# Summing the states of a selective scan by accumulating transposes, with the positions on the partitions

## The chip, the cores and the metric

The kernel runs on one core of one Trainium2 chip. The core has five engines with a queue each: TensorE (PE in the profile; its weight loads are PEld), VectorE (DVE), ScalarE (ACT), GpSimd (POOL) and SyncE (SP), which only issues transfers. The metric is device time in microseconds for one launch. Before the change the median of three runs is 468.6 us (468.32 to 469.52).

## The reference, cut to what matters

The network has two layers, each an attention-like mixer and a mixture of experts, on x of shape (4, 256, 256). The change lies in the mixer of the second layer, a selective scan (Mamba form). Its context input is convolved to u, and from u come the step sizes delta and the vectors B and C of 16 states. The tokens' layer norm, read in the layout (batch, channel, position), is the gate z.

```python
def step(state, xs):                       # one of 256 positions
    d_t, B_t, C_t, u_t = xs
    dA = jnp.exp(d_t[..., None] * A)       # 256 channels x 16 states
    state = state * dA + (d_t * u_t)[..., None] * B_t[:, None, :]
    y_t = jnp.einsum('ben,bn->be', state, C_t)   # the sum over the 16 states
    return (state, y_t)
...
y = y + D[None, :, None] * u
y = y * jax.nn.silu(z)
return jnp.swapaxes(y, 1, 2)               # added to x as rows of positions
```

## The kernel before, in words

The whole program is written by hand, one instruction stream for each engine, with semaphores between them. Four spans matter here.

From 0 to 92 us: attention, gating of the first expert layer, convolution, step sizes. From 92 to 290 us: the scan and the first expert layer, interleaved. From 290 to 308 us: the end of the scan's mixer, and the layer norm after it. From there to the end: the second expert layer, with its routing through memory.

**The scan.** The 4 sequences are taken in 2 halves of 2 (`HALF` = 512 positions), and each half has 16 states, so there are 32 steps `s` (`step_of` gives the half and the state n). A tile of a step is 128 partitions (channels) by `EC` = 2 channel groups by 512 positions. TensorE spreads row n of B and of C over all partitions (`spread`, L538; three PSUM banks `bc_v`, 0 to 2). ScalarE makes the decays (`decay`, L834). VectorE forms the drive (`drive`, L1118), runs the scan instruction (`scan`, L1126) and multiplies the states with C (`read`, L1133) into one of two buffers `prod`. TensorE sums over the states: `sum_states` (L547) multiplies `prod` by the identity and accumulates 16 steps into PSUM banks 3 and 4 (`ssm_y`), channels on the partitions. An fp32 matmul is issued as two instructions in the profile, so a step's two matmuls of 512 columns stand as four rows of 512 columns.

Order of one step on TensorE (`step`): the spread of C for s, the sum of s - 2, the spread of B for s + 2. `read(s)` waits until the sum of s - 2 is done, since it writes the same `prod` buffer. VectorE's own order is read(s-1), drive(s+1), then work for the second layer's weights, then scan(s).

**The experts.** Eight experts, eight slots each. A slot is the matmuls of `hidden` (L615) for expert e and of `outputs` (L628) for expert e - 1. `steps_before` sets how many scan steps stand ahead of a slot: about one step to 3.3 slots. ScalarE empties the hidden banks with the gelu (L905; two banks `hid_a`, 5 and 6), the outputs (L909) and rows turned back for storing (L914, five times). Between two experts it also makes two or three steps' decays, with a table load for each change of function.

**The end.** Once half 1 is summed, `finish` (L1140) adds D times u, `gate_states` (L1253) multiplies by silu of the tokens (`sz`, ScalarE, L953), TensorE transposes the result (L683), VectorE adds it to x (L1293) and takes the statistics of the next layer norm (L1015, then L1020). Half 0 has its `finish` at step 18 and its gating after step 31. `weight_scales` (L1071 to L1087) for the last two pairs of weights stands between these parts.

## Time and profile before

| What | Value |
|---|---|
| Median of 3 runs | 468.6 us (468.32 to 469.52) |
| The profiled execution | 468.68 us; its span 466.9 us |
| Busy: TensorE, VectorE, ScalarE, GpSimd | 295.7, 371.1, 173.2, 215.8 us |
| Mean granted TensorE clock | 0.813 of full speed |
| Read products waiting for sums | 14.4 us in 9 waits |

The span is the time from the first to the last instruction of the profiled execution; 1.8 us of its own time lie around it. In a row of a timeline, `x4` is the number of instructions merged, the second number is from the start of the first to the end of the last, and a bracket is the engine's idle time before it with what ended it. TensorE's rows overlap: a matmul's row ends later than the next one starts, so the cost of one is read from start to start.

### The profile page before, as it was taken

Reading aid. Unit: us, or ns where it says so; the run is one execution under the profiler, and the core shown is the slowest. Engines: PE = TensorE matmul, PEld = TensorE weight load, DVE = VectorE, ACT = ScalarE, POOL = GpSimd, SP = SyncE. Lnnn points to the kernel's source line nnn. Section 1 sums busy time; section 2 is a strip of 40 time slices with the busy share of each in tenths; the row PEclk is TensorE's granted clock in tenths of the full one; section 3 lists DMA queues with packets and bytes.
Section 4 is the critical chain, followed back from the end, with each engine's and each line's share of the span. In section 5 each row is a group of like instructions: output and inputs, shape, how many; then the busy total and the mean of one; then the engine's idle time right before and its main releaser. Section 6 shows DMA issues by size and latency. Waiting matters only on the chain. (4 is left out here: it accounts for less than half of the span.)

```text
span 466.9 us, 4671 instructions
## 1 busy us (share of the span) xinstructions
PE 295.7 (63%) x1467; PEld 193.1 (41%) x1470; DVE 371.1 (79%) x614; ACT 173.2 (37%) x282; POOL 215.8 (46%) x161
## 2 busy tenths in 40 slices
PE   5898994166989989899987605463910934552200
PEld 3455553024578668777763202262400712321100
DVE  0917868999999878996979969989999399999022
ACT  5443266335436644752655012131210233541200
POOL 6354262743343314233233561375076257787474
PEclk9898976559999999999999865965975878875555
DMA  7991000034035615552402030200000312111244
GB/s 179 377 306 63 29 2 0 34 119 140 1 135 181 224 48 200 204 158 91 135 24 67 0 90 1 69 0 1 0 34 34 94 31 67 58 67 47 68 131 139
DMA packets 39242, 42.60 MB, mean 91 GB/s; under 512 B 4090, under 2 KB 35890, under 8 KB 39218
## 3 DMA queue, kind: packets, MB, share of 16 engines
q1 hardware_dynamic: 37170, 37.06, 24.4%
q0 software_dynamic: 2048, 5.25, 3.6%
q8 instruction: 12, 0.20, 0.2%
q14 instruction: 12, 0.10, 0.1%
HBM read 31.81 MB, written 10.49 MB: 91 GB/s over the span
## 5 line engine op out<-in xcount | busy, mean ns | idle before, releaser
L547 PE MATMUL psum<-early,identf 128*128 128x512 f32 x128 | 67.4, 652 | 16.2 <-DVE early L1133 16.2
L1126 DVE TENSOR_TENSOR_SCAN early<-early 128x1024 f32<-128x1024 f32 x27 | 61.6, 2283 | 0.0
L1133 DVE TENSOR_TENSOR early<-psum,early 128x1024 f32<-128x1024 f32 x32 | 38.8, 1213 | 15.1 <-PE psum L547 14.4
L628 PE MATMUL psum<-hT,ring 128*128 128x160 f32 x256 | 45.0, 301 | 2.6 <-ACT xdT L909 2.4
L615 PE MATMUL psum<-xdT,ring 128*128 128x160 f32 x256 | 44.7, 301 | 2.8 <-ACT hT L905 2.7
L615 PEld LDWEIGHTS psum<-xdT,ring 128*128 128x128 f32 x256 | 38.9, 190 | 9.7 <-issue 5.3
L538 PE MATMUL psum<-bc,sel 96*128 96x512 bf16 x64 | 26.2, 419 | 26.0 <-DVE early L1118 12.1
L1517 POOL TENSOR_TENSOR wqb<-wm,wsc 128x1024 bf16<-128x1024 bf16 x11 | 21.0, 1911 | 46.4 <-DVE wm L1110 38.3
L547 PEld LDWEIGHTS psum<-early,identf 128*128 128x128 f32 x128 | 26.5, 209 | 37.7 <-DVE early L1133 17.9
L1505 POOL TENSOR_TENSOR wv<-wv,wm 128x1024 f32<-128x1024 f32 x11 | 23.4, 2131 | 40.4 <-DVE wm L1104 37.6
L628 PEld LDWEIGHTS psum<-hT,ring 128*128 128x128 f32 x256 | 37.9, 190 | 4.6 <-ACT w13T L846 2.8
L1118 DVE TENSOR_TENSOR early<-psum,du 128x1024 f32<-128x1024 f32 x32 | 38.8, 1215 | 0.0
L834 ACT ACTIVATE early<-delta,aneg 128x510 f32<-128x510 f32 x54 | 34.4, 708 | 7.4 <-DVE spare L1231 7.3
L905 ACT ACTIVATE hT<-psum 128x480 f32<-128x480 f32 (+1 forms) x24 | 12.6, 526 | 52.5 <-PE psum L615 52.4
L1511 POOL TENSOR_TENSOR wm<-wv,wm 128x1024 bf16<-128x1024 f32 x11 | 23.5, 2137 | 17.4 <-issue 12.1
L1571 POOL TENSOR_TENSOR hT<-hT,xdT 128x512 f32<-128x512 f32 x12 | 15.2, 1263 | 21.4 <-DVE xdT L1436 21.4
L1500 POOL TENSOR_TENSOR wv<-wraw,wsc 128x1024 f32<-128x1024 f32 x6 | 11.5, 1910 | 29.2 <-DVE wsc L1087 29.2
L1448 DVE TENSOR_TENSOR ring<-ring 128x256 f32<-128x256 f32 x8 | 3.4, 425 | 26.6 <-DMA ring<-routed_out,dest_u 26.6
L538 PEld LDWEIGHTS psum<-bc,sel 96*128 96x128 bf16 x64 | 6.3, 99 | 43.9 <-DVE early L1133 20.6
L728 PE MATMUL psum<-early,ring 128*128 128x256 f32 x32 | 8.7, 439 | 21.1 <-DVE ring L1402 21.1
L1500 POOL TENSOR_TENSOR wv<-early,wsc 128x1024 f32<-128x1024 f32 x5 | 9.6, 1912 | 25.7 <-DVE wsc L1087 25.7
L1581 POOL DMA_INDIRECT ring<-routed_out,dest_u x16 | 15.2, 950 | 10.7 <-DMA routed_out<-erow 6.2
(260 smaller groups left out, 720.1 us busy)
## 6 DMA issues: line engine op xcount, KB each, us to landing
ring<-in_L_ffn_wi_dram SPq DMA_DIRECT2D x8, 1024.0 KB, 8.3
ring<-in_L_ffn_wo_dram SPq DMA_DIRECT2D x8, 1024.0 KB, 6.5
wraw<-in_L_ffn_w_dram SPq DMA_DIRECT2D x7, 512.0 KB, 3.6
routed_out<-erow SPq DMA_DIRECT2D x12, 256.0 KB, 2.1
early<-in_L_ffn_w_dram SPq DMA_DIRECT2D x5, 512.0 KB, 3.5
routed<-zeros SPq DMA_DIRECT2D x1, 1536.0 KB, 11.3
du<-routed SPq DMA_DIRECT2D x12, 128.0 KB, 2.4
dispatched<-zeros SPq DMA_DIRECT2D x1, 1280.0 KB, 14.4
```

Source lines behind the costliest of these rows:

```text
L538: nc.tensor.matmul(bank, sel[:, n if which == "B" else NS + n, :], bc3[:, h * HALF:(h + 1) * HALF], start=True, stop=True).then_inc(bc_v.f ...
L547: mm = nc.tensor.matmul(ssm_y[:, c, :], identf[:], prod[s % 2][:, c, :], start=(n == 0), stop=(n == NS - 1))
L615: mm = nc.tensor.matmul(hidden.bank[:, j * CAP:(j + 1) * CAP], ring_wi[e % 2][:, c, i * P:(i + 1) * P], xdT[:, c, e * CAP:(e + 1) * CAP], ...
L628: mm = nc.tensor.matmul(outputs.bank[:, c * CAP:(c + 1) * CAP], ring_wo[e % 2][:, k, c * P:(c + 1) * P], hT[:, e % 2, k, :], start=(k == 0 ...
L834: nc.scalar.activation(dst[:, :, 1:L], src[:, :, 1:L], ACT.Exp, scale=aneg[:, c, n:n + 1]).then_inc(dA_ready, 1)
L1118: v.tensor_tensor(dbu[s % 2], b_spread, half(du, h), ALU.mult).then_inc(bc_v.emptied, 1)
L1126: v.tensor_tensor_scan(flat(hst[s % 2]), flat(dA[s % NDA]), flat(dbu[s % 2]), 0.0, ALU.mult, ALU.add).then_inc(scan_done, 1)
L1133: v.tensor_tensor(prod[s % 2], c_spread, hst[s % 2], ALU.mult).then_inc(bc_v.emptied, 1)
L1500: g.tensor_tensor(blocks(w_val[own(j)]), blocks(wraws[buf(j)]), spread(wsc[:, j % 2, 2, :]), ALU.mult).then_inc(wv_ready, 1)
L1505: link(g.tensor_tensor(val, val, m, ALU.add))
L1511: g.tensor_tensor(w_low[own(j)], val, m, ALU.subtract).then_inc(wr_ready, 1)
L1517: g.tensor_tensor(blocks(w_out[own(j)]), blocks(w_low[own(j)]), spread(wsc[:, j % 2, 1, :]), ALU.mult).then_inc(wq_ready, 1)
```

## The change

Four parts.

1. `sum_states` no longer multiplies by the identity with `prod` as the moving operand. `add_transposed` makes each 128 by 128 block of `prod` the stationary operand, moves the identity through it in transpose mode, and accumulates into banks 3 and 4. The banks (`ssm_yT`) now hold a sequence each, with the positions on the partitions. A step has 8 such instructions of 128 columns where it had 2 matmuls of 512.
2. D times u is made by ScalarE in place (`take_skip`), once for half 0 ahead of the decay of step 6 and once for half 1 in the block after expert 3's slots. TensorE adds it as eight more transposes in the sums of steps 8 and 24 (`DSTATE`).
3. At the end TensorE transposes the tokens (the gate z) instead of the gated result, ScalarE takes the silu of the transposed rows (for sequences 0 and 1 in place in PSUM, for 2 and 3 into SBUF), and VectorE multiplies and adds, both with the positions on the partitions. `finish` and `gate_states` are gone. Half 0's sums are copied out of PSUM at step 18 (`take_first_sums`).
4. The rotation of `late_a` starts at bank 5 and takes banks 3 and 4 last, and the third transposed shared weight waits until the product of sequence 2 has been added, since its bank was a sum's.

```diff
-        bc_v, ssm_y = banks("bc_v", [0, 1, 2]), psum[:, 3:3 + EC, :]
+        bc_v, ssm_yT = banks("bc_v", [0, 1, 2]), psum[:, 3:3 + EC, :]
-        late_a, late_v = banks("late_a", [4, 5, 6, 3]), banks("late_v", [7, 0, 1, 2])
+        late_a, late_v = banks("late_a", [5, 6, 3, 4]), banks("late_v", [7, 0, 1, 2])
...
+            def add_transposed(rows_c, first, last):
+                for b in range(BH):
+                    for lt in range(LT):
+                        for c in range(EC):
+                            o = lt * DI + c * P
+                            mm = nc.tensor.matmul(ssm_yT[:, b, o:o + P], rows_c[:, c, b * L + lt * P:b * L + (lt + 1) * P], identf[:],
+                                                  start=first and lt == 0 and c == 0, stop=last, is_transpose=True, skip_group_check=True)
+                return mm
...
-                for c in range(EC):
-                    mm = nc.tensor.matmul(ssm_y[:, c, :], identf[:], prod[s % 2][:, c, :], start=(n == 0), stop=(n == NS - 1))
-                mm.then_inc(prod_used, 1)
+                add_transposed(prod[s % 2], n == 0, n == NS - 1).then_inc(prod_used, 1)
+                if n == DSTATE:
+                    pe.wait_ge(skip_ready, EC * (h + 1))
+                    add_transposed(half(u, h), False, False)
...
-            pe.wait_ge(y_ready, NHALF)
             for b in range(B):
-                pe.wait_ge(gated_ready, EC * (b + 1))
-                bank = late_v.take(pe, f"ssm{b}")
+                pe.wait_ge(tok_ready, 2 * TT + EC * (b + 1))
+                bank = late_v.take(pe, f"zT{b}")
...
-                        mm = nc.tensor.transpose(bank[:, o:o + P], gated[:, c, b * L + t * P:b * L + (t + 1) * P], identf[:])
+                        mm = nc.tensor.transpose(bank[:, o:o + P], tok[:, EC * b + c, t * P:(t + 1) * P], identf[:])
...
+                if j == 2:
+                    pe.wait_ge(late_v.emptied, late_v.count(f"zT{BH}"))
...
+            def take_skip(h):
+                act.wait_ge(du_ready, 1)
+                act.wait_ge(ld["dcol"], 16)
+                for c in range(EC):
+                    uu = half(u, h)[:, c, :]
+                    nc.scalar.activation(uu, uu, ACT.Identity, scale=dcol[:, c:c + 1]).then_inc(skip_ready, 1)
...
-            for t in range(TT):
-                act.wait_ge(tok_ready, 2 * TT + t + 1)
-                nc.scalar.activation(sz[:, t, :], tok[:, t, :], ACT.Silu).then_inc(sz_ready, 1)
+            for b in range(B):
+                src = empty(late_v, f"zT{b}")
+                nc.scalar.activation(src if b < BH else szT[b - BH], src, ACT.Silu).then_inc(sz_ready, 1)
...
-            def finish(h):
-                dve.wait_ge(prod_used, (h + 1) * NS)
-                for c in range(EC):
-                    uu = u[:, c, h * HALF:(h + 1) * HALF]
-                    ins = v.scalar_tensor_tensor(uu, uu, dcol[:, c:c + 1], ssm_y[:, c, :], ALU.mult, ALU.add)
-                ins.then_inc(y_ready, 1)
+            def take_first_sums():
+                dve.wait_ge(prod_used, NS)
+                v.tensor_copy(half(u, 0), ssm_yT).then_inc(y_ready, 1)
...
+            products = [late_v.of(f"zT{b}") if b < BH else ssm_yT[:, b - BH, :] for b in range(B)]
+            for b in range(B + 2):
                 if b < B:
+                    if b == BH:
+                        dve.wait_ge(prod_used, STEPS)
+                    dve.wait_ge(sz_ready, b + 1)
+                    v.tensor_tensor(products[b], products[b], u[:, b, 0:HALF] if b < BH else szT[b - BH], ALU.mult).then_inc(y_ready, 1)
+                if 1 <= b <= B:
+                    xb = x[:, 2 * b - 2:2 * b, :]
...
                     v.tensor_tensor(xb, xb, src, ALU.add).then_inc(late_v.emptied, 1)
```

How the instructions move, at the two places that matter.

TensorE, before, scan step 10 between two slots of the experts: L538 are the spreads of C and B, L547 the two matmuls of the sum, L615 and L628 the experts.

```order
L615 MATMUL psum<-xdT,ring 128x160 x2
L628 MATMUL psum<-hT,ring 128x160 x2
L538 MATMUL psum<-bc,sel 128x512 [waits bc_v_emptied]
L547 MATMUL psum<-early,identf 128x512 [waits bc_v_emptied]
L547 MATMUL psum<-early,identf 128x512
L538 MATMUL psum<-bc,sel 128x512 [waits bc_v_emptied]
L615 MATMUL psum<-xdT,ring 128x160 [waits hid_a_emptied]
L615 MATMUL psum<-xdT,ring 128x160
L628 MATMUL psum<-hT,ring 128x160 x2
```

TensorE, after, the same step: L541 are the spreads, L550 the transposes of the sum, L629 and L642 the experts.

```order
L629 MATMUL psum<-xdT,ring 128x160 x2
L642 MATMUL psum<-hT,ring 128x160 x2
L541 MATMUL psum<-bc,sel 128x512 [waits bc_v_emptied]
L550 MATMUL psum<-identf,early 128x128 [waits bc_v_emptied]
L550 MATMUL psum<-identf,early 128x128 x7
L550 MATMUL psum<-identf,u 128x128 [waits skip_ready]
L550 MATMUL psum<-identf,u 128x128 x7
L541 MATMUL psum<-bc,sel 128x512 [waits bc_v_emptied]
L629 MATMUL psum<-xdT,ring 128x160 [waits hid_a_emptied]
L629 MATMUL psum<-xdT,ring 128x160
L642 MATMUL psum<-hT,ring 128x160 x2
```

The sum has become eight instructions of 128 columns with the data as the stationary operand; eight more, of D times u, follow ahead of the spread of B in this step, as in one other of the 32. Nothing else moved here.

VectorE, before, from the last read product (L1133) to the additions to x (L1293): L1253 are the gates, L1071 to L1087 the scales of a pair of weights, L1140 the finish.

```order
L1133 TENSOR_TENSOR early<-psum,early 128x1024 [waits prod_used,scan_done,bc_v_filled]
L1253 TENSOR_TENSOR ring<-u,ring 128x256 [waits sz_ready,y_ready]
L1253 TENSOR_TENSOR ring<-u,ring 128x256 [waits sz_ready] x3
L1071 TENSOR_REDUCE wsc<-early 128x32 [waits wq_ready,ld_w1]
L1077 TENSOR_SCALAR wsc<-wsc 128x32 [waits wscale_step]
L1082 TENSOR_SCALAR wsc<-wsc 128x32 [waits wscale_step]
L1087 RECIPROCAL wsc<-wsc 128x32 [waits wscale_step]
L1140 SCALAR_TENSOR_TENSOR u<-u,dcol,psum 128x512 [waits prod_used]
L1140 SCALAR_TENSOR_TENSOR u<-u,dcol,psum 128x512
L1253 TENSOR_TENSOR ring<-u,ring 128x256 [waits sz_ready,y_ready]
L1253 TENSOR_TENSOR ring<-u,ring 128x256 [waits sz_ready] x3
L1071 TENSOR_REDUCE wsc<-wraw 128x32 [waits wq_ready,ld_w0]
```

VectorE, after, the same stretch: L1159 is the last read product, L1097 to L1113 the scales, L1305 the multiplications by the gate, L1310 the first addition to x.

```order
L1159 TENSOR_TENSOR early<-psum,early 128x1024 [waits prod_used,scan_done,bc_v_filled]
L1097 TENSOR_REDUCE wsc<-early 128x32 [waits wq_ready,ld_w1]
L1103 TENSOR_SCALAR wsc<-wsc 128x32 [waits wscale_step]
L1108 TENSOR_SCALAR wsc<-wsc 128x32 [waits wscale_step]
L1113 RECIPROCAL wsc<-wsc 128x32 [waits wscale_step]
L1097 TENSOR_REDUCE wsc<-wraw 128x32 [waits wq_ready,ld_w0]
L1103 TENSOR_SCALAR wsc<-wsc 128x32 [waits wscale_step]
L1108 TENSOR_SCALAR wsc<-wsc 128x32 [waits wscale_step]
L1113 RECIPROCAL wsc<-wsc 128x32 [waits wscale_step]
L1305 TENSOR_TENSOR psum<-psum,u 128x512 [waits sz_ready] x2
L1310 TENSOR_TENSOR x_rows<-x_rows,psum 128x512 [waits y_ready]
L1305 TENSOR_TENSOR psum<-psum,ring 128x512 [waits sz_ready,prod_used]
```

Ten instructions between the last read product and the additions are gone, the two groups of scales stand together, and four multiplications that read and write PSUM stand among the additions.

## Rows read from the trace of the kernel before

**Rows 1.** Page, second part: granted TensorE clock in 40 slices of 11.7 us

```profile
PEclk9898976559999999999999865965975878875555
```

**Rows 2.** Groups by line: the sums; count, busy us, mean ns, idle before

```profile
L547 PE MATMUL psum<-early,identf 128*128 128x512 f32 x128 | 67.4, 652 | 16.2 <-DVE early L1133 16.2
```

**Rows 3.** Waits: who waited for whom; total us, times, longest

```profile
DVE early L1133 <- PE psum L547: 14.4, 9, 3.5
```

**Rows 4.** Windows, 165 to 180 us: busy time of each engine, clock, DMA

```profile
165.00:180.00 15.00, 15.00 (x88) 12.16 (x87) 12.36 (x13) 7.25 (x11) 3.82 (x2) 1.00 0.47 162
```

**Rows 5.** Timeline, TensorE, one step: start, us, line, count

```profile
166.98 0.38 PE L538 MATMUL psum<-bc,sel 96*128 96x512 bf16 x1
167.20 1.88 PE L547 MATMUL psum<-early,identf 128*128 128x512 f32 x4
...
169.13 0.71 PE L615 MATMUL psum<-xdT,ring 128*128 128x160 f32 x4
...
172.40 0.38 PE L538 MATMUL psum<-bc,sel 96*128 96x512 bf16 x1
```

**Rows 6.** Timeline, VectorE: four of the nine waits before the read products

```profile
161.77 1.23 DVE L1133 TENSOR_TENSOR early<-psum,early 128x1024 f32<-128x1024 f32 x1 [1.82 <-PE psum L547]
...
169.21 1.23 DVE L1133 TENSOR_TENSOR early<-psum,early 128x1024 f32<-128x1024 f32 x1 [2.58 <-PE psum L547]
...
215.08 1.22 DVE L1133 TENSOR_TENSOR early<-psum,early 128x1024 f32<-128x1024 f32 x1 [3.49 <-PE psum L547]
...
239.80 1.22 DVE L1133 TENSOR_TENSOR early<-psum,early 128x1024 f32<-128x1024 f32 x1 [2.44 <-PE psum L547]
```

**Rows 7.** Timeline, ScalarE: one block between two experts

```profile
157.25 0.43 ACT L909 COPY xdT<-psum 128x320 f32<-128x320 f32 x1
...
158.99 3.77 ACT L834 ACTIVATE early<-delta,aneg 128x510 f32<-128x510 f32 x6
...
164.08 0.57 ACT L905 ACTIVATE hT<-psum 128x480 f32<-128x480 f32 x1
```

**Rows 8.** Timeline, TensorE: fp32 transposes at full clock, and one wait for ScalarE

```profile
109.13 1.04 PE L603 MATMUL psum<-identf,hT 128*128 128x128 f32 x8
...
164.70 0.81 PE L615 MATMUL psum<-xdT,ring 128*128 128x160 f32 x4 [1.33 <-ACT hT L905]
...
294.77 1.94 PE L683 MATMUL psum<-identf,ring 128*128 128x128 f32 x16 [1.70 <-DVE u L1140]
```

**Rows 9.** Timeline, TensorE: sixteen fp32 transposes after 7.7 us of waiting

```profile
306.77 3.43 PE L700 MATMUL psum<-identf,tok 128*128 128x128 f32 x16 [7.68 <-DVE tok L1028]
```

**Rows 10.** Windows round those transposes: TensorE clock is the third column from the right

```profile
309.00:310.00 1.00, 1.00 (x7) 1.00 (x6) 1.00 (x3) 0.73 (x2) 1.00 (x1) 0.59 0.00 0
310.00:310.50 0.50, 0.50 (x7) 0.50 (x6) 0.50 (x2) 0.48 (x2) 0.50 (x1) 1.00 0.00 0
```

**Rows 11.** Timeline, TensorE: the last sum

```profile
289.49 3.59 PE L547 MATMUL psum<-early,identf 128*128 128x512 f32 x4 [2.12 <-DVE early L1133]
```

**Rows 12.** Timeline, VectorE, from the last read product to the moments

```profile
289.34 1.43 DVE L1253 TENSOR_TENSOR ring<-u,ring 128x256 f32<-128x256 f32 x4
290.68 1.22 DVE L1071 TENSOR_REDUCE wsc<-early 128x32 f32<-128x1024 f32 x1
...
293.11 1.41 DVE L1140 SCALAR_TENSOR_TENSOR u<-u,dcol,psum 128x512 f32<-128x512 f32 x2 [0.39 <-PE psum L547]
...
295.92 1.21 DVE L1071 TENSOR_REDUCE wsc<-wraw 128x32 f32<-128x1024 f32 x1
...
297.86 1.22 DVE L1293 TENSOR_TENSOR x_rows<-x_rows,psum 128x512 f32<-128x512 f32 x2
...
302.93 0.64 DVE L1020 BATCH_NORM_AGGREGATE mv<-st 128x2 f32<-128x6 f32 x8
```

**Rows 13.** Groups by form: nearest operations to the added ones

```profile
L1040 DVE COPY early<-psum 128x512 f32<-128x512 f32 x4 | 2.6, 686 | 3.1 <-PE psum L408 3.1
...
L962 ACT ACTIVATE ring<-psum 128x512 f32<-128x512 f32 x4 | 2.4, 597 | 18.6 <-PE psum L715 18.6
```

More of the change, by code:

```diff
@@ L237, in shares @@
             return j >= 1 and own(j) == own(j - 1)
+        BH = B // NHALF
+        LT = L // P
+        DSTATE = NS // 2
         ring_flat = ring[:].rearrange("p a b -> p (a b)")
-        sz = ring_flat[:, 0:2048].rearrange("p (t h) -> p t h", h=H)
-        gated = ring_flat[:, 2048:4096].rearrange("p (c t) -> p c t", c=EC)
+        szT = [ring_flat[:, j * HALF:(j + 1) * HALF] for j in range(2)]
         shT = ring_flat[:, 4096:6144].rearrange("p (c t) -> p c t", c=HC)
@@ L935, in _ @@
                         take_outputs(e - 1)
+                    if e == 3:
+                        take_skip(1)
                     while s < min(STEPS, steps_before(k + IC) + AHEAD):
@@ L1232, in _ @@
             ins.then_inc(delta_ready, 1)
-            link(v.tensor_tensor(du[:], delta[:], u[:], ALU.mult))
-            dve.wait_ge(ld["dcol"], 16)
+            v.tensor_tensor(du[:], delta[:], u[:], ALU.mult).then_inc(du_ready, 1)
+            dve.wait_ge(du_ready, 1)
             def expert_rows():
@@ L1245, in expert_rows @@
                 moments(ins)
-            def gate_states(h):
-                dve.wait_ge(y_ready, h + 1)
-                for t in range(h * TT // NHALF, (h + 1) * TT // NHALF):
-                    b, c = divmod(t, EC)
-                    dve.wait_ge(sz_ready, t + 1)
-                    v.tensor_tensor(gated[:, c, b * L:(b + 1) * L], u[:, c, b * L:(b + 1) * L], sz[:, t, :], ALU.mult).then_inc(gated_ready, 1)
             drive(0)
@@ L1264, in _ @@
                 if s == NS + 2:
-                    finish(0)
+                    take_first_sums()
                 if new is not None:
@@ L1281, in _ @@
                     normed()
-                if s == STEPS:
-                    gate_states(0)
             weight_scales(PAIRS_W - 2)
-            finish(NHALF - 1)
-            gate_states(1)
             weight_scales(PAIRS_W - 1)
-            for b in range(B + 1):
+            products = [late_v.of(f"zT{b}") if b < BH else ssm_yT[:, b - BH, :] for b in range(B)]
+            for b in range(B + 2):
                 if b < B:
-                    xb = x[:, 2 * b:2 * b + 2, :]
-                    src = empty(late_v, f"ssm{b}").rearrange("p (t h) -> p t h", t=2)
+                    if b == BH:
[4 more added lines that the diff above has]
+                    xb = x[:, 2 * b - 2:2 * b, :]
+                    dve.wait_ge(y_ready, NHALF - 1 + b)
+                    src = products[b - 1].rearrange("p (t h) -> p t h", t=2)
                     v.tensor_tensor(xb, xb, src, ALU.add).then_inc(late_v.emptied, 1)
-                if b >= 1:
-                    dve.wait_ge(late_v.emptied, late_v.count(f"ssm{b - 1}"))
-                    for t in (2 * b - 2, 2 * b - 1):
+                if b >= 2:
+                    dve.wait_ge(late_v.emptied, late_v.count(f"zT{b - 2}"))
+                    for t in (2 * b - 4, 2 * b - 3):
                         ins = statistics(t)
```

7 lines of the change are left out of this document (4 added, 3 removed).

## The prediction, made before the changed kernel was run

> **What bounds the kernel now.** First the page's clock line: TensorE is granted full speed in the slices from 105 to about 257 us, and mostly less before and after [rows 1]. That stretch holds the experts with the scan. Then the groups by line: the sums over the states (L547) take 67.4 us of TensorE in 128 rows, four for each of 32 steps [rows 2]. Then the waits: VectorE, the busiest engine, waits 14.4 us in nine places for these sums [rows 3]. The window shows who bounds whom: from 165 to 180 us TensorE is busy 15.0 of 15.0 us, VectorE 12.36 [rows 4]. So in the middle of the experts TensorE sets the pace and VectorE the rest, where the weights' and the routing's chains all hang on VectorE. The reader should see that a microsecond saved on TensorE counts only while VectorE is waiting for it, so at most 14.4 us there.
>
> **Cost of a sum.** Before: the sum of 167.20 is followed by the next spread of B, whose slot of experts starts at 169.13; a spread costs what lies from 166.98 to 167.20, 0.22 us, so the sum costs 169.13 - 167.20 - 0.22 = 1.71 us. The whole step runs from 166.98 to 172.40, 5.42 us [rows 5]. After: eight fp32 transposes of 128 columns. Sixteen of them took 1.94 us and eight 1.04 us, so one costs 0.90/8 = 0.11 us from start to start, their weight loads included; 20 records stand for the 20 transposes of the program, so one transpose is one instruction, not two [rows 8]. A sum then costs 0.88 us and saves 0.83 us. The additional transposes for D times u cost 0.88 us, twice. That these accumulate and the old ones did not is not in the trace; accumulation is how the old sum worked at the same PSUM rate, so I take 0.11 us, with 0.22 us (each one issued twice, like the old matmuls) as the upper bound.
>
> The Trainium skill, "TensorE: Matmul & The Clock Gate", section Terms, says that transpose mode is four times faster for fp32. By it a sum would cost 1.71/4 = 0.43 us, all 14.4 us of waits would go, and the time would be about 452 us. The trace shows a factor of two (0.88 against 1.71 us, for the same 1024 columns), and it decides.
>
> **What of it reaches VectorE.** The first of the nine waits is at step 12, the last at step 24 (counted on the 32 rows of L1133). TensorE last waited for VectorE before step 8, so its savings count from the sum of step 6 on, and by the product of step s there are s - 7 sums. Two things are taken off.
> - The transposes of D times u in step 10, 0.88 us. They stand behind the increment that releases the product, so they delay what follows. The second set (step 26) comes after the last wait.
> - Where TensorE waits for ScalarE in the middle of a ScalarE block, what was saved inside the block is lost. The block from 157.25 (outputs) through six decays and two table loads to the gelu, ending at 164.65, has a fixed length of 7.4 us [rows 7]; TensorE waits 1.33 us for its end [rows 8], and one sum (159.75) lies in it. The same happens once more, 31 us later. At the third such place ScalarE had itself been waiting for TensorE, so nothing is lost. Loss: 2 x 0.83.
>
> Bookkeeping at the four waits shown [rows 6]; the other five sum to 14.4 - 10.33 = 4.1 us, about 3.1 before step 20 and 1.0 after. Step 12: saved 5 x 0.83 - 0.88 = 3.3, wait 1.82 gone. Step 13: saved, after the loss, 3.3; waits so far 4.4; about 1.1 stays. Step 20: saved 13 x 0.83 - 0.88 - 1.66 = 8.3; waits that could be gained by then 3.3 + 3.1 + 3.49 = 9.9; 1.6 more stays. Step 24: saved 17 x 0.83 - 0.88 - 1.66 = 11.6; waits that could be gained by then 8.3 + 1.0 + 2.44 = 11.7. VectorE gains **11.6 us** here, and some 2.8 us of waits stay. What is late next is VectorE's own work: in the window of rows 4 it is busy 12.36 us, and 2.8 steps there save TensorE 2.3 of its 15.0, which leaves 12.7, so the two engines end nearly level. VectorE's lead over the following stages is kept: the gathers before the last steps are released by GpSimd's weight work, which follows VectorE.
>
> **Edits at nothing.** ScalarE's two `take_skip` are four activations of 128x512; the nearest row is 0.60 us from PSUM [rows 13], so about 1.2 us a time (with 0.7 us each as upper end, 1.4). The second set lies in the block after expert 3, after which no rows are turned back, so that TensorE's second hidden bank covers it; the decays it delays are for steps two ahead. If that cover were gone, 1.4 us. The copy of half 0's sums: 0.686 us for 128x512 [rows 13], so at most 1.4 us, against 1.41 for the removed `finish` [rows 12]; 0 to -0.3 us, absorbed by the level engines.
>
> **The end.** From 289.34 (last product done) to 297.86 (first addition) VectorE spends 8.52 us. Gates of half 0: 1.34 (to 290.68). The wait of 0.39, the finish and the second gates: from 292.72 to 295.92, 3.20. Removed 4.54 [rows 12]. Added: four multiplications of 128x512; the nearest row is the addition to x, also with an operand in PSUM, two in 1.22 us, so 0.59 from start to start, 2.4 us. Writing to PSUM is not in VectorE's rows: bounds 0.5 and 1.2 us each, so 2.0 to 4.8. I take 2.4. VectorE wants the first silu at 289.34 + 2 x 1.99 = 293.3, in the old clock. The last sum starts at 289.49 at half clock and took 3.59 us [rows 11]; as transposes it takes half of that, to about 291.3. Four transposes at half clock (0.86), ScalarE's silu (0.60) and two hand-overs of 0.15 give 293.1. It just fits, and the later ones come every 0.86 us against VectorE's 1.18 or more. If transposes and silu ran 1 us later, it would cost 1 us less 0.2. Gain at the end 4.54 - 2.4 = **2.1 us**. The third shared weight waits for the addition of sequence 2, some 5 us ahead of the layer norm that TensorE needs next, so it costs nothing.
>
> **The sum.** 468.68 (own time of the profiled execution: span 466.9 and 1.8 around it, 0.1 above the median) - 11.6 - 2.1 = 455.0 us.
>
> **Rivals.**
> 1. *ScalarE takes TensorE's place.* Table loads and decays between experts are of fixed length, and TensorE now arrives sooner. If the sum inside each of six blocks is lost, not two, 4 x 0.83 = 3.3 us come back; with the exposed `take_skip` 4.7: 458 to 460 us. For it: the block of rows 7 ends with TensorE already waiting. Against: only two of the blocks do so. Chance 0.17.
> 2. *The transposes let the clock fall: slower.* The new sums are transposes, and they are 0.88 of the 4.6 us of a step, 19%. If at some points the clock drops from 2.4 to 1.2 GHz there, a step of 5.42 - 0.83 = 4.6 us takes 9.2, that is 3.8 more than before, and it decides from the fourth such step on; with six of the nineteen steps, 6 x 3.8 - 13.7 = 9 us slower, 478 us. Against it: the sixteen transposes from 306.77 on, after a wait of 7.7 us, are all that TensorE did until 310.04 [rows 9], and the granted clock rose from 0.5 to 1.0 at about 309.8 [rows 10]; and 81% of the step stays ordinary matmuls. Chance 0.07.
> The Trainium skill, "TensorE: Matmul & The Clock Gate", section "Part 4: PE-mode transpose", says that the full clock does not engage for transpose mode, since it does not count as busy in the same way; that is this rival. The trace disagrees with it at 309.8 us. By the rule, the last sum and the gate's transposes stay at half clock too, as I assumed anyway.
> 3. *The change doesn't do what it says:* accumulating transposes cost 0.22 us. Then a sum costs 1.76 us and the extra set another 1.76; the scan gains nothing or loses about 1.8 us, and only the end gains: 466.6 to 468.5 us. Against: the records, one for each transpose. Chance 0.05.
> 4. *All the waits go.* ScalarE's blocks shift with TensorE and the five small waits vanish: 14.4 + 2.1 to 3, 451.5 us. Chance 0.10.
>
> **How the numbers follow.** Forecast 0.61 (453 to 457.5), rivals 0.17, 0.07, 0.05, 0.10. The predicted time is 455.0. The range 450.5 to 462 takes in the forecast, ScalarE, all waits gone, and PSUM writes at their dear end (+2.4). What a measurement can tell from no change is 0.3%, 1.4 us. Faster: 0.61 + 0.17 + 0.10 + 0.02 (part of rival 3) = 0.90; the same 0.03; slower 0.07.
>
> **What would show it.** In the changed profile: 272 rows of L550, 0.11 us apart at full clock; the wait of the read product (L1159) for L550 down from 14.4 to about 3 us, and what stays sits behind the stored rows; the clock line still at 9 from 105 to 246 us; the last product about 11.6 us earlier, near 276.6, and the moments of the layer norm about 13.7 us earlier, near 289.2. The forecast is wrong if TensorE's waits for ScalarE grow beyond about 2 us, if the multiplications (L1305) take over 0.7 us, if L1305 waits for L979, or if the clock in the experts' stretch is below 1.00.

## The result, and the profile after

The changed kernel takes 456.97 us in the median of four runs (455.34 to 457.31), beside 469.06 us for the kernel before on the same chip. The ratio is 0.974, 95% interval 0.971 to 0.977. The forecast was 455.0 us with a range of 450.5 to 462.

The profiled execution took 455.34 us, its span 453.3 us. The page, busy times and granted clock, in the manner of [rows 1]:

```profile
PE 279.1 (62%) x1611; PEld 210.8 (46%) x1614; DVE 369.4 (81%) x607; ACT 176.1 (39%) x282; POOL 215.5 (48%) x161
...
PEclk9998966555899989999998555666955968655555
```

TensorE is busy 16.6 us less than before, VectorE 1.7 us less. The clock line shows something that was not forecast: an 8 in the fifteenth slice (159 to 170 us), full speed only from the twelfth on, and half speed from about 246 us, where the kernel before still had 9.

The group of the sums, to be held against [rows 2] (busy us, mean ns, idle before it):

```profile
L550 PE MATMUL psum<-identf,early 128*128 128x128 f32 x256 | 40.3, 310 | 17.6 <-DVE early L1159 17.6
```

The waits, to be held against [rows 3] (total us, times, longest):

```profile
DVE early L1159 <- PE psum L550: 5.0, 3, 2.6
```

All 256 records of the sums are there, one for each transpose (16 more belong to D times u). The waits of the read product fell from 14.4 us in nine places to 5.0 in three. On VectorE's timeline the two large ones sit where the forecast put them, behind the rows that are turned back:

```profile
165.10 1.22 DVE L1159 TENSOR_TENSOR early<-psum,early 128x1024 f32<-128x1024 f32 x1 [2.63 <-PE psum L550]
...
205.90 1.23 DVE L1159 TENSOR_TENSOR early<-psum,early 128x1024 f32<-128x1024 f32 x1 [2.02 <-PE psum L550]
...
227.25 1.23 DVE L1159 TENSOR_TENSOR early<-psum,early 128x1024 f32<-128x1024 f32 x1 [0.30 <-PE psum L550]
```

TensorE at the first of them (start, us, count, and the wait ahead). It is the same place as the 1.33 us wait of [rows 8]:

```profile
156.99 0.60 PE L653 MATMUL psum<-identf,xdT 128*128 128x128 f32 x4
159.75 1.15 PE L629 MATMUL psum<-xdT,ring 128*128 128x160 f32 x4 [2.17 <-ACT hT L920]
160.70 1.27 PE L642 MATMUL psum<-hT,ring 128*128 128x160 f32 x4
161.77 1.27 PE L629 MATMUL psum<-xdT,ring 128*128 128x160 f32 x4
162.84 1.03 PE L642 MATMUL psum<-hT,ring 128*128 128x160 f32 x4
163.71 0.38 PE L541 MATMUL psum<-bc,sel 96*128 96x512 bf16 x1
163.93 1.04 PE L550 MATMUL psum<-identf,early 128*128 128x128 f32 x8
164.80 0.38 PE L541 MATMUL psum<-bc,sel 96*128 96x512 bf16 x1
```

Two things stand here. The wait for ScalarE grew from 1.33 to 2.17 us, by 0.84, the saving of the one sum inside ScalarE's block, as forecast. And behind it the experts' matmuls run at half clock: four groups take 3.96 us (159.75 to 163.71), where in the kernel before the same four stand 0.65, 0.54, 0.55 and 0.54 us apart, 2.28 in sum. The half clock costs 1.68 us on the path. At 163.93 to 164.80 the sum at full clock is seen: 0.87 us for eight transposes.

Where the 13.6 us of the two spans' difference lie:

| Stretch | before | after | gained |
|---|---|---|---|
| to the first read product | 96.7 | 94.3 | 2.4 |
| first to last read product | 191.5 | 181.6 | 9.9 |
| last read product to the first moment (L1020, L1046) | 14.7 | 13.2 | 1.5 |
| from there to the end of the span | 164.0 | 164.2 | -0.2 |

The forecast had 0, 11.6, 2.1 and 0. The first row, a head start of 2.4 us before the scan, is followed up in experiments 1 and 5.

### The profile page after: what moved, and what is told of

It is laid out like the page before. It is cut to its first block and busy times, and to the rows that moved or that the text cites. A ratio compares the mean times of both kernels' runs of the same rounds, so it can differ in the third digit from the quotient of the medians.

```text
span 453.3 us, 4953 instructions
## 1 busy us (share of the span) xinstructions
PE 279.1 (62%) x1611; PEld 210.8 (46%) x1614; DVE 369.4 (81%) x607; ACT 176.1 (39%) x282; POOL 215.5 (48%) x161
## 5 line engine op out<-in xcount | busy, mean ns | idle before, releaser
L550 PE MATMUL psum<-identf,early 128*128 128x128 f32 x256 | 40.3, 310 | 17.6 <-DVE early L1159 17.6
L629 PE MATMUL psum<-xdT,ring 128*128 128x160 f32 x256 | 46.1, 308 | 4.5 <-ACT hT L920 4.3
L642 PE MATMUL psum<-hT,ring 128*128 128x160 f32 x256 | 46.0, 306 | 2.6 <-ACT xdT L924 2.4
L541 PE MATMUL psum<-bc,sel 96*128 96x512 bf16 x64 | 27.6, 439 | 31.6 <-DVE early L1159 17.4
L550 PEld LDWEIGHTS psum<-identf,early 128*128 128x128 f32 x256 | 35.9, 162 | 22.2 <-DVE early L1159 18.2
L1159 DVE TENSOR_TENSOR early<-psum,early 128x1024 f32<-128x1024 f32 x32 | 38.7, 1209 | 5.7 <-PE psum L550 5.0
L629 PEld LDWEIGHTS psum<-xdT,ring 128*128 128x128 f32 x256 | 40.3, 196 | 6.1 <-ACT hT L920 4.8
L642 PEld LDWEIGHTS psum<-hT,ring 128*128 128x128 f32 x256 | 38.9, 194 | 3.9 <-ACT w13T L861 2.8
L541 PEld LDWEIGHTS psum<-bc,sel 96*128 96x128 bf16 x64 | 6.4, 101 | 38.9 <-DVE early L1159 20.4
```

What stands on the lines that cost most here:

```text
L541: nc.tensor.matmul(bank, sel[:, n if which == "B" else NS + n, :], bc3[:, h * HALF:(h + 1) * HALF], start=True, stop=True).then_inc(bc_v.f ...
L550: mm = nc.tensor.matmul(ssm_yT[:, b, o:o + P], rows_c[:, c, b * L + lt * P:b * L + (lt + 1) * P], identf[:], start=first and lt == 0 and c ...
L629: mm = nc.tensor.matmul(hidden.bank[:, j * CAP:(j + 1) * CAP], ring_wi[e % 2][:, c, i * P:(i + 1) * P], xdT[:, c, e * CAP:(e + 1) * CAP], ...
L642: mm = nc.tensor.matmul(outputs.bank[:, c * CAP:(c + 1) * CAP], ring_wo[e % 2][:, k, c * P:(c + 1) * P], hT[:, e % 2, k, :], start=(k == 0 ...
L1159: v.tensor_tensor(prod[s % 2], c_spread, hst[s % 2], ALU.mult).then_inc(bc_v.emptied, 1)
```

## Experiments

**1. The changed kernel again.** No edit.

> The changed kernel once more, unaltered. Theory A (the gain is the sums' length on TensorE, 9.9 us in the scan and 1.5 us at its end, and the 2.4 us by which the profiled execution was ahead when the scan began are chance): the ratio to the kernel before is again 0.974, within 0.003, while the first spread that waits for VectorE moves between 90.9 and 93.3 us from profile to profile. Rival B (the head start belongs to the change): the scan again begins near 90.9 us and the median is near 455.5 us. The drop of TensorE's clock at 160 us comes back if it belongs to the 2.17 us wait for ScalarE before it, and not if it is chance.

Measured: 458.24 us, ratio 0.974 (0.969 to 0.978). The profiled execution has span 456.3. First read product at 94.5 us, first to last read product 183.2 us, waits of VectorE 6.7 us in four places, 13.2 us to the first moment. The time repeats within 0.3%. As to the head start this run decides nothing: the scan again begins early, which spoke for rival B, and the median lies 2.7 us above the 455.5 that rival B wanted. The drop at 160 us did not come back: in the windows the clock is 1.00 there, and the half clock stands elsewhere, from 129 to 132 us and from 190 to 194 us (a window's columns: its length; busy us and count of TensorE, its weight loads, VectorE, ScalarE, GpSimd; clock; DMA share; GB/s):

```profile
160.00:163.00 3.00, 1.34 (x10) 1.34 (x11) 2.75 (x3) 2.07 (x3) 0.19 (x2) 1.00 0.04 15
...
190.00:194.00 4.00, 4.00 (x19) 4.00 (x19) 3.88 (x5) 0.02 (x1) 0.00 (x0) 0.57 0.22 70
```

Both follow a wait of TensorE of over 2 us (2.30 us for VectorE, ended at 127.82, and 2.17 us for ScalarE, ended at 189.30). The one at 190 us makes a wait of VectorE that the first profile does not have, 1.78 us at 195.73.

**2. Each transpose issued twice.**

```diff
-                            mm = nc.tensor.matmul(ssm_yT[:, b, o:o + P], rows_c[...], identf[:], ..., is_transpose=True, ...)
+                            for again in range(2):
+                                mm = nc.tensor.matmul(ssm_yT[:, b, o:o + P], rows_c[...], identf[:], ..., is_transpose=True, ...)
```

> The changed kernel with each accumulating transpose issued twice (so its states are counted twice in the output). Theory A: a sum takes 8 x 0.22 = 1.75 us as before the change, so the 9.9 us of the scan go back and only the 1.5 us of the end stay, less 1.76 us for each of the two sets for D times u: 467 to 469 us, with VectorE's read product waiting for the sums 13 us or more again. Rival C (the gain comes from something other than the length of the sum, such as the accumulation by positions or the work moved off VectorE): the time stays under 462 us.

Measured: 470.39 us, ratio 1.001 (0.999 to 1.003), 1.4 us above the expected range. The whole gain is gone: from the kernel before it can't be told apart by time. VectorE's waits for the sums:

```profile
DVE early L1161 <- PE psum L551: 16.8, 11, 3.5
```

First to last read product 193.7 us, 2.2 more than before. The doubled first set for D times u, 1.76 us by the price of a transpose, stands ahead of all eleven waits and makes up the larger part of it; the second set comes behind the last wait, and its price is in no wait. The doubled sum itself, 1.75 us from start to start against 1.71, adds a little at every step. At the end of the scan 1.3 of the 1.5 us stay. Rival C falls: with the sum as long as before, nothing of the change is left in the scan.

**3. The same instructions without transpose mode.**

```diff
-                                                  start=..., stop=last, is_transpose=True, skip_group_check=True)
+                                                  start=..., stop=last, skip_group_check=True)
```

> The changed kernel with the same instructions without the transpose mode: ordinary fp32 matmuls with the product of states as the stationary operand and the identity as the moving one, which the profile should show as two instructions each. Same result. Theory A: a sum takes 8 x 0.22 us, as with doubled transposes, so 467 to 469 us. Theory D (transposes count less for TensorE's clock than matmuls): the same busy time as with doubled transposes, but the granted clock is 1.00 where that one has it at 0.50, in the stretches 97 to 118 us and 246 to 257 us; if both show the same clock there, D falls. Rival E: an ordinary matmul in this form costs as little as a transpose (0.11 us), 457 us.

Measured: 470.32 us, ratio 1.002 (0.999 to 1.004), 1.3 us above the expected range. The profile shows two instructions for each block, 512 in all for the sums, and waits of 17.5 us. So transpose mode is what makes the block cheap: one instruction in place of two. Rival E falls. The granted clock of the two kernels, doubled transposes first:

```profile
246.00:257.00 11.00, 10.48 (x92) 9.70 (x91) 10.93 (x12) 6.71 (x11) 3.83 (x2) 1.00 0.12 40
```

```profile
246.00:257.00 11.00, 10.48 (x91) 9.84 (x90) 10.93 (x12) 6.60 (x11) 3.83 (x2) 1.00 0.12 42
```

Busy time and clock (third column from the right) agree; theory D does not show there. From 97 to 118 us its sign does not show either: both switch between the two levels, and the mean clock is 0.83 with transposes and 0.78 with ordinary matmuls, so the transposes have no less.

**4. The kernel before with half of its sums.** Only 256 of the 512 columns are summed after the first state.

```diff
+                cols = HALF if n == 0 else HALF // 2
                 for c in range(EC):
-                    mm = nc.tensor.matmul(ssm_y[:, c, :], identf[:], prod[s % 2][:, c, :], ...)
+                    mm = nc.tensor.matmul(ssm_y[:, c, 0:cols], identf[:], prod[s % 2][:, c, 0:cols], ...)
```

> The kernel before with its sums over half of the columns (256 of each 512) in all steps but the first of each half; the rest of the sum is left out. No transposes in the sums, none for D times u, the end of the scan unchanged. Theory A: a sum takes about 0.9 us, TensorE's share of the gain comes alone: the scan is 10 to 12 us shorter and the end as before, 456.5 to 458.5 us. Rival F (the transposes cost part of the gain through the clock): the scan gains 12 us or more here, and no matmul between 120 and 246 us runs at half clock.

Measured: 459.24 us, ratio 0.978 (0.974 to 0.982), 0.7 us above the expected range; first to last read product 181.4 us and 14.7 us to the first moment, both as expected, waits 4.9 us in four places. TensorE's share of the gain comes without any transpose in the sums, and so does the half clock, behind a wait of 2.18 us:

```profile
160.97 0.81 PE L617 MATMUL psum<-xdT,ring 128*128 128x160 f32 x4 [2.18 <-ACT hT L907]
161.62 0.97 PE L630 MATMUL psum<-hT,ring 128*128 128x160 f32 x4
162.38 1.27 PE L617 MATMUL psum<-xdT,ring 128*128 128x160 f32 x4
163.44 1.27 PE L630 MATMUL psum<-hT,ring 128*128 128x160 f32 x4
```

Rival F falls in both parts: the scan gains 10.1 us, not 12, and there is half clock without the transposes.

**5. The kernel before again.** No edit.

> The kernel before once more, for a second profile of it. Theory A (the head start of 2.4 us and the drops of TensorE's clock are chance from one execution to the next): ratio 1.000 within 0.004, the scan from the first to the last read product again 191.5 us within 0.5, its start between 94 and 97 us. Rival B (the head start comes with the change): the first read product starts at 96.7 us again within 0.3, as in the first profile.

Measured: 469.45 us, ratio 1.001 (0.998 to 1.004). First read product at 95.7 us, first to last 191.5 us, waits 14.4 us in the same nine places. Before the scan the kernels have the same instructions, and over thirteen profiles the first read product starts between 92.9 and 96.7 us, in the two of the kernel before at 96.7 and 95.7, in the unaltered changed kernel at 94.3 and 94.5, and in experiment 9, which differs from it only at the end of the scan, at 96.6. The second profile of the kernel before lies 1.0 us from the first, outside the 0.3 us of rival B. So the 2.4 us of the first comparison don't need the change.

The traces show what they go with. There are two places, near 20 and near 43 us, where TensorE is at half clock for about 3.5 us in some executions and at full clock in others. Two windows over them (columns as above), of the kernel before, of the changed kernel, and of experiment 8:

```profile
17.00:27.00 10.00, 8.82 (x27) 4.74 (x28) 6.83 (x18) 4.74 (x19) 4.92 (x3) 0.83 1.07 376
40.00:50.00 10.00, 8.24 (x33) 6.63 (x33) 5.67 (x11) 5.15 (x6) 5.76 (x3) 0.83 0.33 106
```

```profile
17.00:27.00 10.00, 9.56 (x33) 5.09 (x34) 6.09 (x17) 4.96 (x20) 4.83 (x3) 1.00 1.07 376
38.00:48.00 10.00, 8.40 (x34) 7.05 (x35) 5.42 (x12) 5.02 (x6) 5.32 (x3) 0.83 0.32 106
```

```profile
17.00:27.00 10.00, 9.23 (x32) 5.04 (x33) 6.42 (x18) 5.30 (x22) 4.92 (x3) 1.00 1.07 376
38.00:48.00 10.00, 8.24 (x41) 6.81 (x40) 6.91 (x14) 5.14 (x6) 5.66 (x3) 1.00 0.31 106
```

The kernel before has both stretches, the changed kernel's first profile one, experiment 8 none, and its scan begins soonest. Over the thirteen profiles the scan begins at 92.9 us with none of them, at 94.3 to 95.9 with one (seven profiles) and at 95.7 to 96.7 with both (five). Experiment 9 has both and experiment 3 one, so neither kernel form is bound to a number; whether the kernel before meets them more often (both in its two profiles) is open.

**6. The turned-back rows three slots later.**

```diff
-                if i == 2 and done_rows < len(rows_after) and rows_after[done_rows] == e - 2:
+                if i == 5 and done_rows < len(rows_after) and rows_after[done_rows] == e - 2:
```

(on TensorE and ScalarE, and the store's line on SyncE likewise)

> The changed kernel with the turned-back rows (their transposes on TensorE, their copy on ScalarE, their store) three slots of the experts later, so that the slot behind ScalarE's block no longer needs the hidden bank that the block holds up. Theory A (what is left of VectorE's waits, 5.0 and 6.7 us in the two profiles, comes from TensorE's two waits of 2.17 us for ScalarE, each of which took back one sum's saving): these two waits fall under 0.5 us, VectorE's waits for the sums to 1 to 3 us, and the time by 3 to 4.5 us, to 453 to 455 us. Rival G (they come from TensorE's own work, the experts between the sums): VectorE's waits stay at 4 us or more and the time within 1.4 us of the changed kernel's. The clock drop near 160 us should be gone if the wait before it is its cause.

Measured: 451.86 us, ratio 0.965 (0.960 to 0.971), 1.1 us below the expected range. There is no wait of VectorE for the sums at all, and first to last read product is 176.5 us. The expectation left 1 to 3 us of waits; a likely reason is that it didn't count that the half clock behind TensorE's wait, 1.68 us, would go with it. TensorE at the slot that had waited 2.17 us, now without a wait and at full clock:

```profile
163.04 0.71 PE L642 MATMUL psum<-hT,ring 128*128 128x160 f32 x4
163.59 0.60 PE L653 MATMUL psum<-identf,xdT 128*128 128x128 f32 x4
164.02 0.71 PE L629 MATMUL psum<-xdT,ring 128*128 128x160 f32 x4
164.57 0.71 PE L642 MATMUL psum<-hT,ring 128*128 128x160 f32 x4
```

```profile
150.00:165.00 15.00, 14.08 (x110) 13.36 (x110) 14.82 (x13) 9.85 (x14) 6.18 (x3) 1.00 0.51 176
```

Rival G falls: what was left of the waits came from TensorE standing still for ScalarE's block. This version beats both kernels, by 3.5% and by over 1%.

**7. D times u in the sum of state 4 for half 0.**

```diff
-        DSTATE = NS // 2
+        DSTATE = (4, NS // 2)
...
-                if n == DSTATE:
+                if n == DSTATE[h]:
```

> The changed kernel with the transposes of D times u for half 0 in the sum of state 4 in place of state 8, where TensorE still waits for VectorE by 2.3 us; same result. Theory A (they stand on the path, 0.88 us): every wait of VectorE behind step 10 is 0.9 us shorter in sum, and the time falls by 0.5 to 0.9 us. Rival H (they cost nothing where they were, since TensorE's wait for ScalarE at 160 us takes up what they would give): TensorE's wait there grows by 0.88 us to 3.05 us, and VectorE's waits and the time stay.

Measured: 456.11 us, ratio 0.973 (0.968 to 0.978); the time alone can't tell 0.9 us. The profile can: the first remaining wait is 1.76 us where the changed kernel has 2.63, and TensorE's wait for ScalarE stays 2.17.

```profile
164.50 1.23 DVE L1159 TENSOR_TENSOR early<-psum,early 128x1024 f32<-128x1024 f32 x1 [1.76 <-PE psum L550]
```

Each of the two has one stretch of half clock ahead of this wait, at 129 us here and at 160 us there; the second profile of the changed kernel, which has its stretch at 129 us too, has 2.58. So 0.8 to 0.9 us were on the path, and rival H falls.

**8. Another order at the end.** TensorE takes the gate of sequences 0 and 1 ahead of the last sum, and VectorE does their multiplications between the two groups of scales.

```diff
             weight_scales(PAIRS_W - 2)
-            weight_scales(PAIRS_W - 1)
...
                     v.tensor_tensor(products[b], products[b], ..., ALU.mult).then_inc(y_ready, 1)
+                    if b == BH - 1:
+                        weight_scales(PAIRS_W - 1)
```

> The changed kernel with another order at the end: TensorE transposes the gate of sequences 0 and 1 ahead of the last sum, and VectorE does their two multiplications between the two groups of scales of weights. Theory I (the second group's first integer operation takes 0.92 us in place of 0.18 because GpSimd's multiplication, released by the first group, is under way, and it ends with it): here that operation falls behind the end of GpSimd's multiplication and takes 0.18 us, and the way from the last read product to the moments is 12.4 to 12.7 us in place of 13.2. Rival J (the 0.92 us belong to that operation, its data or the half clock of TensorE): it takes 0.92 us again and the way stays 13.2 us.

Measured: 457.30 us, ratio 0.974 (0.969 to 0.979), which can't be told from the changed kernel; the profile decides. The rows of the changed kernel show VectorE's second group of scales, and GpSimd beside it:

```profile
278.95 1.16 DVE L1097 TENSOR_REDUCE wsc<-wraw 128x32 f32<-128x1024 f32 x1
279.12 1.91 POOL L1517 TENSOR_TENSOR wv<-early,wsc 128x1024 f32<-128x1024 f32 x1 [7.33 <-DVE wsc L1113]
280.15 0.92 DVE L1103 TENSOR_SCALAR wsc<-wsc 128x32 int32<-128x32 int32 x1
281.10 0.18 DVE L1108 TENSOR_SCALAR wsc<-wsc 128x32 f32<-128x32 f32 x1
```

L1103 starts at 280.15 and ends at 281.07, and GpSimd's multiplication ends at 281.03. With the other order, on VectorE and GpSimd:

```profile
279.23 1.91 POOL L1520 TENSOR_TENSOR wv<-early,wsc 128x1024 f32<-128x1024 f32 x1 [7.33 <-DVE wsc L1115]
...
280.66 1.21 DVE L1099 TENSOR_REDUCE wsc<-wraw 128x32 f32<-128x1024 f32 x1
281.90 0.18 DVE L1105 TENSOR_SCALAR wsc<-wsc 128x32 int32<-128x32 int32 x1
```

GpSimd's multiplication is over at 281.14, and the operation takes 0.18 us with the same data. TensorE is at full clock by then, but its clock is not the cause: in the changed kernel the same operation of the first group takes 0.18 us at half clock (278.25 us), and in experiment 9 that of the second takes 0.92 us at full clock (282.26 us). Rival J falls. The way to the first moment is 12.88 us, 0.33 less than 13.21 but short of the expected 12.4 to 12.7: VectorE now comes to the silus so early that it waits for each of the two, about 0.15 us a time.

**9 and 10. Sixty-four transposes at the end, and as many instructions of ordinary matmuls.**

```diff
+                        for again in range(4):
-                        mm = nc.tensor.transpose(bank[:, o:o + P], tok[...], identf[:])
+                            mm = nc.tensor.transpose(bank[:, o:o + P], tok[...], identf[:])
```

```diff
+                        for again in range(2):
-                        mm = nc.tensor.transpose(bank[:, o:o + P], tok[...], identf[:])
+                            mm = nc.tensor.matmul(bank[:, o:o + P], tok[...], identf[:], start=True, stop=True)
```

> The changed kernel with each transpose of the gate at the end of the scan issued four times in a row into the same place (same result), so that TensorE does nothing but fp32 transposes for some 14 us at half clock after the last read product. Theory A (transposes raise TensorE's clock as matmuls do): the granted clock goes from 0.50 to 1.00 within 3 to 7 us of dense transposes, and they then stand 0.11 us apart in place of 0.22. Theory D (transposes don't count for the clock): all 64 stand 0.22 us apart and the clock stays 0.50 to the end of them. The silus come later, so the end of the scan is some 3 to 9 us longer; that says nothing of the change.

> The changed kernel with each transpose of the gate at the end of the scan done as an ordinary fp32 matmul with the identity, twice in a row into the same place (same result): two instructions for each, so the same number of instructions as with transposes issued four times. Both theories: the clock rises to 1.00 some microseconds into the dense stretch. Theory A: at the same distance from its start as with the transposes, within 1.5 us. Theory D: only here.

Measured: 460.61 and 459.49 us, one run each. The clock in windows, with transposes alone (TensorE has been at them since 279.26, after a wait of 3.92 us):

```profile
281.00:282.00 1.00, 1.00 (x7) 1.00 (x6) 1.00 (x2) 0.00 (x0) 0.77 (x1) 0.50 0.00 0
282.00:283.00 1.00, 1.00 (x11) 1.00 (x10) 0.97 (x2) 0.00 (x0) 1.00 (x1) 0.93 0.54 111
283.00:284.00 1.00, 1.00 (x12) 1.00 (x11) 0.72 (x3) 0.48 (x1) 0.28 (x2) 1.00 1.07 365
```

With ordinary matmuls behind the last sum (since 277.92, after 3.93 us):

```profile
282.00:283.00 1.00, 1.00 (x7) 1.00 (x6) 0.41 (x2) 0.00 (x0) 0.48 (x1) 0.50 0.95 317
283.00:284.00 1.00, 1.00 (x8) 1.00 (x8) 0.04 (x1) 0.58 (x1) 1.00 (x1) 0.61 0.76 216
284.00:285.00 1.00, 1.00 (x12) 1.00 (x11) 0.66 (x1) 0.00 (x0) 0.43 (x1) 1.00 0.08 28
```

Nothing but transposes brought the clock from 1.2 to 2.4 GHz after 2.9 us; with matmuls it took 5.9 us. The distance differs by more than the 1.5 us expected, and the sooner one is the transposes'. Theory D falls: transposes raise the clock. The other profiles show that the difference is not one between transposes and matmuls: at this same place, with transposes alone, the clock rose after 3.1 to 3.6 us in four of them (experiments 1, 6, 8 and 11). In experiment 8 TensorE began at 277.46 us:

```profile
279.00:280.00 1.00, 1.00 (x6) 1.00 (x5) 0.85 (x2) 0.73 (x2) 0.77 (x1) 0.50 0.00 0
280.00:281.00 1.00, 1.00 (x8) 1.00 (x7) 0.95 (x2) 0.02 (x1) 1.00 (x1) 0.66 0.00 0
281.00:282.00 1.00, 0.83 (x8) 0.59 (x6) 0.96 (x2) 0.57 (x2) 0.14 (x1) 1.00 0.03 8
```

In the first profile of the changed kernel and in experiment 7 TensorE ended 5.4 us of dense transposes at half clock, and the clock rose only 0.4 and 0.7 us later. What makes one execution differ from another is open.

**11. Experiments 6 and 8 together.**

> The changed kernel with the turned-back rows three slots later and with the new order at the end, both at once; same result. Theory A (the two act in different stretches): 5 us from the first, 0.3 us from the second, as each measured alone in its profile, 451.5 us and a ratio of 0.963; no wait of VectorE for the sums, and 12.9 us from the last read product to the first moment. Rival K (a run without VectorE's waits moves TensorE's half clock elsewhere, and the end meets it): the end takes 14 us or more and the time is above 453 us.

Measured: 451.05 us, ratio 0.964 (0.960 to 0.968); first to last read product 176.3 us, 12.88 us to the first moment, a single wait of 0.16 us for the sums. In the profile the two add up. From experiment 6 alone it can't be told apart by time (451.86 us), only by the rows. Rival K falls.

## Why the prediction was right, and where it was not

**The cost of a sum: right.** 0.87 us measured, 0.88 forecast from [rows 8]. An accumulating transpose costs what one that doesn't accumulate does. Doubling it (experiment 2) gives the whole gain back, halving the old sum (experiment 4) gives the same scan without transposes. The Trainium skill's factor of four ("TensorE: Matmul & The Clock Gate", Terms) would have made it 0.43 us; the rows of the changed kernel stay at a factor of two.

**What reaches VectorE: mechanism right, one term left out.** The length of the scan is the same number plus VectorE's waits in all these profiles:

| Kernel | first to last read product | waits for the sums | difference |
|---|---|---|---|
| before, before again | 191.5, 191.5 | 14.4, 14.4 | 177.1, 177.1 |
| doubled, ordinary | 193.7, 194.3 | 16.8, 17.5 | 176.9, 176.8 |
| after, after again | 181.6, 183.2 | 5.0, 6.7 | 176.6, 176.5 |
| half of the old sums | 181.4 | 4.9 | 176.5 |
| D times u early | 180.7 | 4.1 | 176.6 |
| other order at the end | 183.1 | 6.6 | 176.5 |
| rows later | 176.5 | 0.0 | 176.5 |

So the waits are the whole matter of the scan's length. The forecast left 2.8 us of them, and 5.0 and 6.7 were found. The step that failed is the one that took TensorE's clock as 1.00 through the experts. One stretch at half clock costs 1.68 us; the first profile has one between 120 and 230 us, the second has two. 5.0 - 1.68 = 3.3 and 6.7 - 3.36 = 3.3 us, if the second profile's stretches cost what the first one's was measured to cost: without them the bookkeeping would have missed by 0.5 us. The profile of experiment 8 fits too: with two such stretches ahead of it (126 to 131 and 161 to 165 us) its first wait is 4.25 us, 1.62 more than with one. The transposes of D times u at 0.88 us (experiment 7) and the loss of 0.84 us at each of two places behind ScalarE's block held.

**Why the clock fell.** Rival 2 had the clock fall through the transposes and decide the sign. The clock did fall, but not for that reason: it fell in the kernel with the halved old sums as well (experiment 4), it did not with doubled transposes (experiment 2), and transposes alone raise it (experiments 8 and 9). What the profiles have in common is the wait. In the four whose waits of TensorE at 127 to 130 us and in front of the turned-back rows' slots are 1.26 to 1.46 us (before, before again, doubled, ordinary), the clock is 1.00 from 120 to 246 us. The other nine have waits of 2.17 to 2.31 us at these places, 23 in all, and each has one or two stretches of half clock from 120 to 230 us, 11 in all; each stretch begins within 1.5 us of the end of such a wait, and none of the twelve shorter waits has one. With the rows later (experiment 6) there is neither a wait nor half clock at 160 and 190 us, and what is left is one stretch behind the 2.30 us wait for VectorE at 128 us, which costs nothing. Not every such wait has one: in the first profile one of three. So the half clock goes with the longer waits that the faster sum makes, and 1.68 us each time is a cost of the change as far as these profiles go. That the wait is its cause isn't shown: the kernels with the longer waits also give TensorE less work between them, and nothing was run that parts the two. Nor is the length of a wait a rule for the whole kernel: near 41 us all thirteen profiles have a wait of 1.69 or 1.70 us for VectorE, and behind it seven have a stretch of half clock and six have none. The Trainium skill, "TensorE: Matmul & The Clock Gate", section "Part 4: PE-mode transpose", says that the full clock does not engage for transpose mode; experiment 9 speaks against it, with the clock at 1.00 from 282.1 us in a row of nothing but transposes.

**The end: one term mis-sized.** Forecast 4.54 - 2.4 = 2.1 us, measured 1.5. The four multiplications cost 0.60 us from start to start, against the 0.59 taken, and no silu was late. Missing are 0.74 us of L1103: by taking away the gates and the finish, the change moved the second group of scales to where GpSimd multiplies with the scales of the first. In the kernel before [rows 12] the finish and the second gates stood between them, and the two groups never met GpSimd. 2.1 - 0.74 is 1.4 us. Experiment 8 shows that it is the meeting with GpSimd. The Trainium skill, "SBUF — State Buffer", section "Who interferes with whom", has a port pair that VectorE and GpSimd hold exclusively, one at a time; here the trace agrees, with 0.92 us against 0.18 and the ends 0.04 us apart.

**The time.** 468.68 - 9.9 - 1.5 is 457.3 us, and the four runs have 457.0 in the median, 2.0 us above the forecast. The profiled execution's 455.34 came nearer the forecast, but by a head start of 2.4 us before the scan, one stretch of half clock fewer, that the forecast didn't hold. So part of the agreement of 455.0 with that execution is luck: two terms were too large by 2.3 us together.

**The signs that were named.** TensorE's waits for ScalarE (the hidden banks' group) rose to 4.3 us in two places, which the text had called a sign against it, at over 2 us. It was badly set: two places with 1.33 + 0.84 us are 4.3 us by the forecast's own loss. The clock below 1.00 in the experts' stretch was the sign that did point at the miss. Rival 1 did not come about: the second median of the changed kernel, 458.24 us, lies in its range, but TensorE's other waits for ScalarE between 120 and 246 us that last about 1 us or more are 0.92, 1.10 and 1.52 us in both kernels, so only the two blocks of the forecast took a sum's saving. Rival 3's cost was put into the changed kernel by experiments 2 and 3; they take 470.4 and 470.3 us, some 2 us more than the 466.6 to 468.5 it had. Rival 4 did not come about in the changed kernel either; all waits gone is what experiment 6 makes of it, and rival 4's 451.5 us are near the 451.9 measured.

## What to carry to other kernels

A sum over tiles in fp32 costs half as much on TensorE if the tile is the stationary operand of an accumulating transpose, since that is one instruction and the ordinary product is two; the result has its axes exchanged, which the consumers must want. When an engine gets faster, follow its new, longer waits for others: they take back what was saved between them, and here stretches of half clock came behind some of them. Moving one dependent piece of work (the turned-back rows) off the bank that it held up was worth 5 us, two fifths of what the change itself brought. And taking work out between two instructions of VectorE can set the second against GpSimd.

## What the runs showed of the hardware that was not expected

- Stretches of half clock of 3 to 4 us behind waits of TensorE of 2.17 to 2.31 us, in work that is otherwise dense: behind 11 of 23 such waits, and behind none of 12 of 1.26 to 1.46 us. The one that was measured cost 1.68 us.
- From the start of dense work at half clock to full clock it took 2.9 to 3.6 us with transposes alone in five profiles (experiments 1, 6, 8, 9 and 11) and 5.9 us with mostly matmuls (experiment 10), while 5.4 us of transposes ended at half clock in the changed kernel and in experiment 7; the same kind of work gives quite different delays.
- A 128x32 integer operation of VectorE took 0.91 or 0.92 us in place of 0.18 while GpSimd multiplied, in each of the profiles in which the two meet.
- The stretch before the scan, with the same instructions, varies by 3.8 us from profile to profile (first read product at 92.9 to 96.7 us), more than any single term disputed here; it goes with the number of stretches of half clock near 20 and 43 us, none, one or both.
